# Two fold pairs moved ahead of a join, into other PSUM banks, and the minima's transposes behind later tiles

**Profile.** One profiled execution on the slowest core, in us unless ns is written; L12 is line 12 of the kernel. 1 busy time (PEld: TensorE's weight loads), 2 busy tenths in 40 slices (PEclk: granted clock), 3 DMA queues, 4 the chain that ended last, 5 costly groups with the idle time before them and its releaser, 6 DMA issues. The chain is left out here.

```text
span 797.0 us, 10824 instructions
## 1 busy us (share of the span) xinstructions
PE 756.5 (95%) x3358; PEld 518.4 (65%) x3358; DVE 639.9 (80%) x879; ACT 601.1 (75%) x886; POOL 417.4 (52%) x296
## 2 busy tenths in 40 slices
PE   7999999999999999999999999999997598999994
PEld 6788888888888888888877666545443253354441
DVE  5999999998775776789889779899579987989703
ACT  6788888886878787777777757859966777887582
POOL 1000000003676676777877767842965878679901
PEclk9999999999999999999999999999999899999998
DMA  8999999996879898997988995999899999999992
GB/s 340 415 416 416 416 415 417 417 412 252 274 270 321 288 308 283 323 313 265 355 289 309 318 337 164 296 251 263 236 300 268 277 305 299 290 285 287 286 287 86
DMA packets 100516, 246.05 MB, mean 309 GB/s; under 512 B 5842, under 2 KB 59252, under 8 KB 84212
## 3 DMA queue, kind: packets, MB, share of 16 engines
q1 hardware_dynamic: 90912, 178.28, 61.6%
q0 software_dynamic: 9216, 67.11, 30.9%
q10 hardware_dynamic: 340, 0.08, 0.0%
HBM read 174.15 MB, written 20.97 MB: 245 GB/s over the span
## 5 line engine op out<-in xcount | busy, mean ns | idle before, releaser
L501 POOL TENSOR_SCALAR mask<-adjT_high 128x512 int8<-128x512 f32 x96 | 155.7, 1624 | 250.5 <-ACT adjT_high L959 250.3
L1038 DVE TENSOR_TENSOR adjT_low<-ps,adjT_high 128x512 fp32r<-128x512 f32 x192 | 128.3, 684 | 52.2 <-ACT adjT_high L959 51.5
L1038 DVE TENSOR_TENSOR split_low<-work,split_high 128x1024 fp32r<-128x1024 f32 (+1 forms) x129 | 155.9, 1216 | 16.0 <-ACT split_high L840 4.4
L730 PEld LDWEIGHTS ps<-ident,work 128*128 128x128 f32 x1024 | 126.6, 140 | 52.3 <-issue 30.1
L840 ACT ACTIVATE split_high<-work 128x1024 fp32r<-128x1024 f32 x127 | 133.8, 1061 | 32.6 <-PE ps L581 24.1
L730 PE MATMUL ps<-ident,work 128*128 128x128 f32 x1024 | 152.9, 272 | 0.0
L959 ACT ACTIVATE adjT_high<-ps 128x512 fp32r<-128x512 f32 x192 | 113.1, 597 | 49.1 <-PE ps L730 44.1
L761 PE MATMUL ps<-work,values 128*128 128x512 f32 x256 | 115.5, 602 | 6.6 <-ACT work L931 6.5
L761 PE MATMUL ps<-late_rows,values 128*128 128x512 f32 x256 | 115.5, 607 | 3.7 <-ACT late_rows L931 3.7
L581 PE MATMUL ps<-split_high,adjT_high 128*128 128x512 f32 x256 | 100.6, 393 | 3.7 <-DVE split_low L1038 3.7
L581 PE MATMUL ps<-split_low,adjT_high 128*128 128x512 f32 x256 | 100.1, 391 | 0.0
(11 more groups left out here) (116 smaller groups left out, 1192.0 us busy)
## 6 DMA issues: line engine op xcount, KB each, us to landing
work<-in_adj SPq DMA_DIRECT2D x32, 2048.0 KB, 9.5
work<-in_adj SPq DMA_DIRECT2D x63, 1024.0 KB, 12.5
work<-mask_dram POOLq DMA_DIRECT2D x32, 1024.0 KB, 10.2
late_rows<-mask_dram POOLq DMA_DIRECT2D x32, 1024.0 KB, 8.9
mask_dram<-mask SPq DMA_DIRECT2D x64, 256.0 KB, 3.4
turned_pens<-mask_dram SPq DMA_DIRECT2D x34, 256.0 KB, 4.6
pens<-mask_dram SPq DMA_DIRECT2D x30, 256.0 KB, 5.1
x_rows<-in_x SPq DMA_DIRECT2D x32, 64.0 KB, 9.5
```

The source lines that it names most:

```text
L501: nc.gpsimd.tensor_scalar(mask[:, batch % MASKS, first:first + GW], turned_part(g, k), 0.0, None, ALU.is_le).then_inc(masks_pool, 1)
L730: mm = nc.tensor.transpose(ps[:, k % 4, u * P:(u + 1) * P], work[:, s, c:c + P], ident[:, :])
L1038: return nc.vector.tensor_tensor(low, whole, high.bitcast(fp32), ALU.subtract)
```

**Old kernel.**

- median of 3 runs: 799.76 us (797.46 to 800.62)
- the profiled execution's own time: 798.77 us
- its span: 797.0 us
- TensorE matmul busy: 756.5 us (95%)
- VectorE busy: 639.9 us (80%)
- ScalarE busy: 601.1 us (75%)
- GpSimd busy: 417.4 us (52%)
- DMA: 246.05 MB, mean 309 GB/s

**Computes.**

```python
def filter(x, evals, evecs, t):            # evecs is adj
    x_spec = einsum('nk,nc->kc', evecs, x)
    return einsum('nk,kc->nc', evecs, exp(-evals * t)[:, None] * x_spec)

def attend(x, adj, W, a):
    Wh = x @ W                             # 4096 x 128
    e = leaky_relu((Wh @ a[:128])[:, None] + (Wh @ a[128:])[None, :], 0.2)
    mask = (adj > 0) | eye(4096)
    return softmax(where(mask, e, -9e15), axis=1) @ Wh

x = layernorm(x + filter(x, evals, adj, t))
x = layernorm(x + attend(x, adj, W, a))
```

**Modification.** The third chunk's folds of pairs 8 and 9 stand at tiles 3 and 4 of the second chunk, ahead of the join at tile 6, and keep their minimum in banks 6 and 7. The first half of the third pair's fold reads banks 6 and 7 and writes banks 2 and 3; the turn of the first sums into bank 6 waits for it. The mask tiles of the first two pairs no longer wait for the first sum's scaling, which moves from tile 2 to tile 5. The first two finishes begin at tiles 10 and 16 rather than 14 and 20, while ScalarE's part of the finishes stands two tiles later. The minima are transposed at tile 18 or 20 rather than 16, reduced at tiles 25 and 26 rather than 27 and 28, and spread at tile 23 rather than 19. The sums of the second chunk are copied behind two exponents of the third rather than ahead of them, and those of the third chunk behind three as before.

```diff
--- before.py
+++ after.py
@@ -89,6 +89,7 @@
         return [(c, j) for j in pairs]
 
     THIRD = 8
+    AHEAD_FOLDS = 2
     BACK_TASKS = {
         2: chunk_tasks(0, (0, 1)),
         3: chunk_tasks(0, (2, 3)),
@@ -108,7 +109,7 @@
         6: tuple(range(0, 24)) + (27, 28, 29, 30),
         7: (6, 8, 10, 11, 20, 21, 22, 23, 26, 27, 29, 30),
     }
-    LATE_STEPS = {1: (7, 8, 9, 11, 12, 13, 15, 16, 18, 20, 22, 24),
+    LATE_STEPS = {1: (3, 4, 8, 9, 11, 13, 14, 16, 18, 20, 22, 24),
                   2: (0, 2, 4, 6, 8, 10, 12, 14, 16, 18, 20, 22)}
     IN_BACK = sum(len(BACK_TASKS[g]) for g in range(2, GROUPS))
     IN_FIRST = IN_BACK + len(FIRST_TASKS)
@@ -120,7 +121,7 @@
             return n % 5
         if n < IN_FIRST:
             return (0, 1, 4, 7)[(n - IN_SIXTH) % 4]
-        return (2, 3, 0, 1)[(n - IN_FIRST) % 4]
+        return (0, 1, 2, 3)[(n - IN_FIRST) % 4]
 
     def use_of_place(n):
 
@@ -398,7 +399,7 @@
                     sp.wait_ge(nearest_taken, 2 * (user_before(n) + 1))
                 elif pen_place(n) in (2, 3, 4, 7):
                     sp.wait_ge(setup_done, 1)
-                if n == IN_FIRST:
+                if n == IN_FIRST + AHEAD_FOLDS:
                     sp.wait_ge(factor_used, 1)
                 sp.dma_start(pen_places[pen_place(n)], mask_dram[j, c, :, :, :]).then_inc(pens_in[pen_place(n)], 16)
 
@@ -765,6 +766,7 @@
 
             def turn_attended(i):
                 pe.wait_ge(shift_made, 2 + i // 2 + (1 if i // 2 < 3 else 0))
+                pe.wait_ge(nearest_taken, 2 * (IN_FIRST + AHEAD_FOLDS) + 1)
                 if i % 2 == 1:
                     pe.wait_ge(rows_taken, i)
                 turn_sum(GROUPS + i, sum_of(i))
@@ -798,10 +800,10 @@
                             turn_attended(2 * c - 2)
                         if t == 12:
                             turn_attended(2 * c - 1)
-                        if t == 16 and c + 1 < CHUNKS:
+                        if t == (18 if c == 1 else 20) and c + 1 < CHUNKS:
                             pe.wait_ge(rows_taken, 2 * c)
                             turn_nearest(c + 1, c + 2)
-                        if t == 19 and c + 1 < CHUNKS:
+                        if t == 23 and c + 1 < CHUNKS:
                             spread_least(c + 2)
             for t in range(TILES - LAST_TILES, TILES):
                 attend(JOINED, t, (1,))
@@ -1001,20 +1003,17 @@
                             if c * TILES + t == bent_after(n, early):
                                 bend(n, early)
                     if c > 0:
-                        if t == 2 and c == JOINED:
+                        if t == (1 if c < JOINED else 2) and c > 1:
                             copy_attended(2 * c - 2)
                             copy_attended(2 * c - 1)
-                        if t == (15 if c < JOINED else 22):
+                        if t == (17 if c < JOINED else 22):
                             centre(GROUPS + 2 * c - 2)
-                        if t == (16 if c < JOINED else 23):
+                        if t == (18 if c < JOINED else 23):
                             scale_rows(GROUPS + 2 * c - 2)
-                        if t == (21 if c < JOINED else 26):
+                        if t == (23 if c < JOINED else 26):
                             centre(GROUPS + 2 * c - 1)
-                        if t == (22 if c < JOINED else 27):
+                        if t == (24 if c < JOINED else 27):
                             scale_rows(GROUPS + 2 * c - 1)
-                if c == 1:
-                    copy_attended(2 * c)
-                    copy_attended(2 * c + 1)
             copy_attended(GROUPS - 2)
             copy_attended(GROUPS - 1)
 
@@ -1186,21 +1185,23 @@
                 dve.wait_ge(dst_ready, j // 2 + 1)
                 dve.wait_ge(nearest_set, 1)
                 dve.wait_ge(nearest_taken, 2 * n + i)
-                if n == IN_FIRST and i == 0:
+                if n == IN_FIRST + AHEAD_FOLDS and i == 0:
                     dve.wait_ge(sumT_ready, GROUPS + 2)
                 opens, closes = i == 0 and (c, j) in ((2, THIRD), (3, 0)), i == 1 and j == PAIRS - 1
                 pen, here = pen_places[pen_place(n)][:, i, :], minus_dst[:, 2 * j + i:2 * j + i + 1]
                 rows = nearest[:, c * CHUNK:(c + 1) * CHUNK]
+                late = n - IN_FIRST
+                here_kept = ps[:, 6:8, :] if 0 <= late < AHEAD_FOLDS else ps[:, 2:4, :]
+                kept = ps[:, 6:8, :] if (late, i) == (AHEAD_FOLDS, 0) else here_kept
                 if n < IN_FIRST:
                     taken = nc.vector.scalar_tensor_tensor(rows, pen, here, rows, ALU.add, ALU.min)
                 elif opens:
-                    taken = nc.vector.tensor_scalar(ps[:, 2:4, :], halves(pen), here, None, ALU.add)
+                    taken = nc.vector.tensor_scalar(here_kept, halves(pen), here, None, ALU.add)
                 elif closes and c == JOINED:
                     taken = nc.vector.scalar_tensor_tensor(halves(rows), halves(pen), here, ps[:, 2:4, :],
                                                            ALU.add, ALU.min)
                 else:
-                    taken = nc.vector.scalar_tensor_tensor(ps[:, 2:4, :], halves(pen), here, ps[:, 2:4, :],
-                                                           ALU.add, ALU.min)
+                    taken = nc.vector.scalar_tensor_tensor(here_kept, halves(pen), here, kept, ALU.add, ALU.min)
                     if closes:
                         own.then_wait(taken)
                         taken = nc.vector.tensor_tensor(halves(rows), ps[:, 2:4, :], halves(rows), ALU.min)
@@ -1312,21 +1313,22 @@
                 for t in range(TILES):
                     if t not in POOL_TILES[c]:
                         lift(c, t)
-                    if c == 1 and t == 2:
+                    if c == 1 and t == 5:
                         scale_first_sum()
                     if c == 1 and t == 6:
                         join_sums()
-                    if t == 14 and c < JOINED:
+                    begin = 10 if c == 1 else 14
+                    if t == begin and c < JOINED:
                         finish = finish_attention(2 * c - 2)
-                    if t == 20 and c < JOINED:
+                    if t == begin + 6 and c < JOINED:
                         finish = finish_attention(2 * c - 1)
-                    if 14 <= t <= 18 or 20 <= t <= 24:
+                    if begin <= t <= begin + 10:
                         next(finish, None)
                     if t in LATE_STEPS.get(c, ()):
                         take_both(n)
                         n += 1
-                    if c + 1 < CHUNKS and t in (27, 28):
-                        find_least(c + 2, t - 27)
+                    if c + 1 < CHUNKS and t in (25, 26):
+                        find_least(c + 2, t - 25)
                 if c + 1 < CHUNKS:
                     make_shift(c + 1, c + 2)
                     keep_shift(c + 1)
```

**Forecast.** VectorE sets the pace between 570 and 640 us, DMA the last chunk. Folds 5.4 us less about 1.5 leave 4 us; copies add up to 1; DMA cuts 4 or 5 to 3.3: 799.8 - 3.3 = 796.5 us, range 791.5 to 801.5.

**Outcome.** Run time stayed within half a per cent, up by 0.31%.

The changed kernel takes 801.88 us (median of 9 runs, 800.74 to 805.36) against 799.76 us before (797.46 to 800.62; this median is of 9 runs too, not of 3 as the table above has it): a ratio of 1.0031, with an interval of 1.0017 to 1.0045. It is slower, by about 2.1 us of the medians.

The account below looks back on a forecast made before the run.

Parts of the forecast that it names:

- the folds fit into the wait before the join: Before the join: two fold pairs, 5.4 us, go into VectorE's 10.13 us wait; third chunk's minima found 4 us earlier.
- the room that the prediction had seen there: Only the stretch with a DMA share of 0.88 has room, (1.04 - 0.88) x 20 = 3.2 us.
- the price of finishing four tiles sooner: First finish, behind the join: it may wait for its turned rows, so about 1.5 us is taken off.
- comes perhaps 2 us earlier: Spread moved behind four more tiles: TensorE fills its old wait with products; the next shift comes perhaps 2 us earlier.
- its way to the other side: Spread behind about 7 us of products comes later, first mask adds start late, full DMA carries it: 803 us; slower by over 0.5%: 0.13.
- DMA paces the last chunks: Last chunk: ScalarE waits 1.48 us per pair for the mask add, DMA share 1.04; gain cut to about 3.3 us.
- The copies behind two exponents: Boundary to the third chunk: copying the sums behind a first exponent saves up to 1 us.

**Why the prediction was wrong.**

It said 796.5 us, between 791.5 and 801.5 us, and a time within 0.5% of before as the likeliest outcome. The kernel takes 801.88 us: slower by 0.31%, just outside the range. That the time stayed so close to that of before is luck: a gain of 3.9 us and losses of 6.4 us, of which the forecast saw 1.5 us, nearly cancel. The main cause is the move of the finishes, which the prediction priced at 1.5 us of VectorE's time: with VectorE's and ScalarE's finishes alone put back where they stood, the changed kernel takes 796.96 us, a ratio to before of 0.9969 (0.9959 to 0.9979) instead of 1.0031, 5.0 us less. With the transposes and spreads of the minima back in their old places as well as without, the moved finishes cost the same: 1.0019 against 0.9958, and 1.0031 against 0.9969.

**Right: the folds fit into the wait before the join, and that pays.** The prediction moved 5.4 us of folding into a wait of 10.13 us, took 4 us of it to the minima and about 3.3 us to the end. The early folds alone, with all else as before, gave 795.57 us, a ratio of 0.9951, or 3.9 us; the reduction of the third chunk's minima came 51.6 - 45.7 = 5.9 us earlier, counted from the join. DMA rose from a share of 0.88 to 1.05 in the stretch from 600 to 620 us of the span, the room that the prediction had seen there.

**Wrong: the price of finishing four tiles sooner.** The step that failed is "I take off about 1.5 us, because the first finish now asks for its turned rows four tiles sooner and may wait for them." VectorE meets the first two reciprocals before TensorE has turned the sums, and stands 1.48 + 2.03 = 3.5 us. These are not its own loss only. The lifts behind them are late, GpSimd issues the mask adds late (one waited 5.10 us for its lift and went out 4.9 us later than with the early folds alone), and DMA, which paces the last chunks, is left at a share of 0.86 in the stretch from 600 to 620 us of the span, where it had 1.05 with the early folds alone. So the room that the folds had filled was open again. DMA has little room to make this up: from 640 to 780 us its share is 1.03 or more in all 20 us stretches but one. VectorE's part alone, put onto the early folds, cost 2.4 us (0.9951 to 0.9981): it waited 1.48 + 2.53 = 4.0 us, found the minima 4.3 us later, and left DMA at 0.82 in that stretch. Not all of the wait reached the end. By the Trainium skill, PSUM — Partial Sum Buffer, Engine vs sequencer instructions, VectorE's queue is strictly first in, first out; the trace agrees, as no lift passes a reciprocal that waits 2.03 us.

**Not priced at all: ScalarE's part of the finishes, two tiles later.** The prediction did not mention it. It is the likely source of what lies between the 2.4 us of VectorE's part and the 5.0 us of both; the two were measured in kernels that differ in the other parts too. The store of the first finished rows stands in SyncE's order ahead of loads of mask tiles; it was issued at 617.75 us with the early folds alone, at 620.92 us with VectorE's finishes early as well, and at 624.73 us in the changed kernel. SyncE in the changed kernel, then with the early folds alone:

```profile
624.73 0.39 SPq L443 DMA_DIRECT2D out<-x_rows  x1
```

```profile
617.75 0.39 SPq L443 DMA_DIRECT2D out<-x_rows  x1
```

From 620 to 640 us DMA stood at 1.06 with the early folds alone, at 1.05 with VectorE's finishes early too, and at 1.00 in the changed kernel, where it was at 0.55 from 622 to 624 us, just ahead of the late store and loads. That is about 1 us of missed DMA work, less than the 2.6 us to be explained, and VectorE waited for none of these mask tiles in the changed kernel. No run moved ScalarE's part alone, so this half is argued from traces and stays open.

**Wrong in sign: the spread "comes perhaps 2 us earlier".** It came 2.4 us later at the first boundary (639.42 us against 637.00) and 3.5 us later at the second. The tiles put ahead of it had to wait for mask adds, so TensorE did not simply fill its old wait. Late spreads alone, in the kernel before, cost 0.22% (800.94 us), about 1.8 us. In the changed kernel they were not the main cause: with the minima put back and the finishes left early it still took 801.31 us, 1.0019. The prediction had this effect as its way to the other side, at 803 us. The time came out near that, but mostly by another way: the late minima account for 0.11 to 0.12% of it, the moved finishes for 0.61 to 0.62%.

**Right in kind, used wrongly: DMA paces the last chunks.** With 8 of the 32 mask adds of the last two chunks cut to half their size, as much as 4 adds, the kernel before took 797.55 us, 0.9969, so DMA does bind; the gain stops there because TensorE is close behind, with ScalarE waiting 7.86 us for it at the end. The prediction used the full DMA to cap a gain, in the stretch with a share of 0.88. It did not ask whether a part of the change would leave DMA idle there again, though its own way to the other side rests on that for the spread. Nor is idle DMA priced one for one: with VectorE's finishes early it missed 4.6 us of work in that stretch for 2.4 us at the end, and with the finishes put back in the changed kernel but the minima still late, 4 us between 640 and 660 us for about 0.7 us of the medians.

**The copies behind two exponents** were given up to 1 us of gain. Putting them back alone left 801.51 us, 1.0026 against 1.0031: no difference that can be told, though TensorE's wait at that boundary halved, from 6.26 to 3.11 us.

**What to carry to other kernels.**

When a shared resource is nearly full for the rest of the kernel, price every move by whether it starts that resource's next job later: here two waits of 4.0 us together, on an engine that feeds DMA, cost 2.4 us at the end. A step that consumes another engine's result should be placed by when that result is ready, and moving work out of its way earlier is no reason to move the consumer forward as well. A change of several parts is best taken apart: here one part gained 3.9 us, and the others lost 6.4 us.

**What the runs showed that had not been expected.**

DMA at the same share of 1.05 delivered mask adds at two paces in the fourth chunk: one per 3.66 us in the kernel before and one per 3.95 us over six pairs in the run with the minima put back, before it returned to 3.66. The fastest kernel, with the early folds alone, has the slow pace too, 3.77 to 3.97 us over four pairs. The cause stays open. And the start of the join varied from 582.87 to 585.82 us between the profiled runs, by causes ahead of the change; a comparison of two single traces is better made against an event next to the change than against the start of the span.
